# Edge MLP of a four-layer GNN: source rows and first gathers ahead of the destination rows, first four half groups in pairs

### Which function is being tuned?

```python
h = jnp.maximum(_layernorm(x), 0.0)
def mish(x): return x * jnp.tanh(jax.nn.softplus(x))
edge_feat = jnp.concatenate([h[src], h[dst], edge_attr], axis=-1)   # 512 + 512 + 64
a = mish(edge_feat @ W1 + b1)
messages = mish(a @ W2 + b2)
agg = segment_sum(messages, dst)
u = mish(jnp.concatenate([h, agg], axis=-1) @ W3 + b3)
x = x + layernorm(h + (u @ W4 + b4)) * gamma + beta
```

### What does the change do?

In `edge_tables` all five blocks of source rows are made before the five of destination rows, on TensorE, ScalarE and VectorE; the casts of W2 are spread over the source blocks. The clearing of `total` and the first sixteen gathers move from `edge_mlp_pass` into the GpSimd program of `edge_tables`, behind a semaphore for the stored table. In `edge_mlp_pass` the steps of units 0 and 1, then of 2 and 3, are interleaved on ScalarE and VectorE, and `hot_rows(0, 0)` moves ahead of them.

```diff
-def edge_mlp_pass(pg, table_src, by_dst, w_attr, w_attr_rest, w2, later, total):
+def edge_mlp_pass(pg, table_src, by_dst, w_attr, w_attr_rest, w2, later, gathers, total):
...
-            nc.gpsimd.memset(total[:, :, :], 0.0).then_inc(cleared, 1)
-            for g in range(RING):
-                gather_rows(g, g)
-                for k in range(TG):
-                    gather(g, g, k)
             for n in range(AHEAD - 1):
                 low_of_first(n, n // 2, n % 2)
...
-            for n in range(AHEAD):
+            for n in range(0, AHEAD, 2):
                 for one in (grow1, square1, log1, share1):
-                    if one != share1 or n < AHEAD - 1:
-                        one(n, n % 2)
+                    for u in range(2):
+                        if one != share1 or n + u < AHEAD - 1:
+                            one(n + u, u)
...
-            dve.wait_ge(cleared, 1)
             for g in range(2):
                 hot_columns(g, g)
                 block_rows(g, g)
-            for n in range(AHEAD):
-                clamp1(n, n % 2)
-                if n < AHEAD - 1:
-                    final1(n, n // 2, n // 2, n % 2)
+            hot_rows(0, 0)
+            for n in range(0, AHEAD, 2):
+                for u in range(2):
+                    clamp1(n + u, u)
+                for u in range(2):
+                    if n + u < AHEAD - 1:
+                        final1(n + u, n // 2, n // 2, u)
             hot_columns(2, 0)
             block_rows(2, 0)
-            hot_rows(0, 0)
...
+class EdgeGathers:
+    def __init__(self, pg, ctx):
+        self.got = pg.sb("e_got", [P, RING * TG, 2 * D], BF16, ctx)
+        self.idx = pg.sb("e_idx", [P, RING, TG], U32, ctx)
+        self.sems = gather_sems(pg, ctx, "e", RING)
+    def rows(self, pg, pool, g, r):
+        pool.sem_inc(self.sems["passed"], 1)
+        pg.nc.gpsimd.tensor_copy(self.idx[:, r, :], pg.src_row[:, bass.ds(g * TG, TG)])\
+            .then_inc(self.sems["idx_copied"], 1)
+        pool.wait_ge(self.sems["idx_copied"], g + 1)
+        pool.sem_inc(self.sems["passed"], 1)
...
         def _(pe):
...
             for b in range(NB):
                 if b >= 2:
                     pe.wait_ge(src_taken, b - 1)
-                    pe.wait_ge(to_taken, b - 1)
                 accumulate(nc, src_ps[b % 2][0:BN, :], ...).then_inc(src_made, 1)
+            for b in range(NB):
+                if b >= 2:
+                    pe.wait_ge(to_taken, b - 1)
                 accumulate(nc, dst_ps[b % 2][0:BN, :], ...).then_inc(to_made, 1)
...
         def _(pool):
-            nc.gpsimd.memset(w_attr_rest[HID:P, :], 0.0)
+            nc.gpsimd.memset(w_attr_rest[HID:P, :], 0.0).then_inc(cleared, 1)
+            pool.wait_ge(cleared, 1)
+            nc.gpsimd.memset(total[:, :, :], 0.0).then_inc(cleared, 1)
+            pool.wait_ge(cleared, 2)
+            pool.wait_ge(table_stored, 16 * NB)
+            for g in range(RING):
+                gathers.rows(pg, pool, g, g)
+                for k in range(TG):
+                    gathers.gather(pg, table, g, k)
...
                 sp.dma_start(table[nodes_of(b), :], rows[:, b, :, :].rearrange("p a d -> p (a d)"))\
-                    .then_inc(stored, 16)
-            sp.wait_ge(stored, 16 * (2 + NB))
+                    .then_inc(table_stored, 16)
+            sp.wait_ge(stored, 16 * 2)
+            sp.wait_ge(table_stored, 16 * NB)
```

More of the change, by code:

```diff
@@ L1500, in edge_mlp_pass @@
     bias2 = later.bias2
+    got, sems = gathers.got, gathers.sems
     with ExitStack() as ctx:
-        got = pg.sb("e_got", [P, RING * TG, 2 * D], BF16, ctx)
-        idx = pg.sb("e_idx", [P, RING, TG], U32, ctx)
         hot = pg.sb("e_hot", [P, 2 * TG, P], BF16, ctx)
@@ L1517, in edge_mlp_pass @@
         sum_ps = [ctx.enter_context(nc.psum_tensor(f"e_sum_ps{n}", [P, D], FP32)) for n in range(2)]
-        sems = gather_sems(pg, ctx, "e", RING)
-        (cleared, hot_ready, scattered, hotT_ready, dst_ready, pre_ready, grown1, clamped1, act1_chain, den1_ready,
+        (hot_ready, scattered, hotT_ready, dst_ready, pre_ready, grown1, clamped1, act1_chain, den1_ready,
          mish1_ready, low1, two_ready, two_biased, grown2, clamped2, act2_chain, den2_ready, mish2_ready,
@@ L1522, in edge_mlp_pass @@
             ctx.enter_context(nc.semaphore(f"e_{n}")) for n in (
-                "cleared", "hot_ready", "scattered", "hotT_ready", "dst_ready", "pre_ready", "grown1", "clamped1",
+                "hot_ready", "scattered", "hotT_ready", "dst_ready", "pre_ready", "grown1", "clamped1",
                 "act1_chain", "den1_ready", "mish1_ready", "low1", "two_ready", "two_biased", "grown2",
@@ L1566, in _ @@
         def _(pool):
[L1567 to L1580, removed]
             def low_of_first(n, r, u):
@@ L1597, in body @@
                     if u == 0:
-                        gather_rows(g + RING, r)
-                    gather(g + RING, r, 2 * u)
-                    gather(g + RING, r, 2 * u + 1)
+                        pool.wait_ge(pre_ready, 2 * (g + RING) + 2)
+                        gathers.rows(pg, pool, g + RING, r)
+                    gathers.gather(pg, table_src, r, 2 * u)
+                    gathers.gather(pg, table_src, r, 2 * u + 1)
                 low_of_second(n, u)
-            nc.gpsimd.memset(total[:, :, :], 0.0).then_inc(cleared, 1)
-            for g in range(RING):
-                gather_rows(g, g)
-                for k in range(TG):
-                    gather(g, g, k)
             for n in range(AHEAD - 1):
@@ L2050, in layer2, with gather, edge_tables @@
         out_rows(pg, later, total)
-def edge_tables(pg, later, table, by_dst, w_attr, w_attr_rest, w2):
+class EdgeGathers:
[9 more added lines that the diff above has]
+        pool.sem_inc(self.sems["passed"], 1)
+    def gather(self, pg, table, r, k):
+        pg.nc.gpsimd.indirect_dma_start(
+            out=self.got[:, r * TG + k, :], out_offset=None, in_=table,
+            in_offset=bass.IndirectOffsetOnAxis(ap=self.idx[:, r, k:k + 1], axis=0))\
+            .then_inc(self.sems["arrived"][r * TG + k], 16)
+def edge_tables(pg, later, table, by_dst, w_attr, w_attr_rest, w2, gathers, total):
     nc = pg.nc
@@ L2063, in edge_tables @@
         turn_ps = ctx.enter_context(nc.psum_tensor("dst_turn_ps", [P, 2, P], FP32))
-        dst_made, dst_taken, src_made, src_high, src_taken, to_made, to_taken, to_high, w_high, stored = (
+        dst_made, dst_taken, src_made, src_high, src_taken, to_made, to_taken, to_high, w_high, stored, table_stored, cleared = (
             ctx.enter_context(nc.semaphore(f"tables_{n}"))
             for n in ("dst_made", "dst_taken", "src_made", "src_high", "src_taken", "to_made", "to_taken", "to_high",
-                      "w_high", "stored"))
+                      "w_high", "stored", "table_stored", "cleared"))
         spans = [(0, P), (P, NT - P)]
@@ L2087, in _ @@
             nc.scalar.copy(w_attr[:, :], later.attr[:, :]).then_inc(w_high, 1)
-            for f in range(4):
-                nc.scalar.copy(w2[:, 0, f, :], later.big[:, 2, f, :]).then_inc(w_high, 1)
             for b in range(NB):
+                if b < 4:
+                    nc.scalar.copy(w2[:, 0, b, :], later.big[:, 2, b, :]).then_inc(w_high, 1)
                 act.wait_ge(src_made, b + 1)
                 nc.scalar.copy(rows[:, b, 0, :], src_ps[b % 2][0:BN, :]).then_inc(src_high, 1)
+            for b in range(NB):
                 act.wait_ge(to_taken, b + 1)
@@ L2111, in _ @@
                                         ALU.subtract).then_inc(src_taken, 1)
+                if b < 4:
+                    dve.wait_ge(w_high, b + 2)
+                    nc.vector.tensor_tensor(w2[:, 1, b, :], later.big[:, 2, b, :], w2[:, 0, b, :], ALU.subtract)
+            for b in range(NB):
+                dve.wait_ge(to_made, b + 1)
+                nc.vector.tensor_tensor(x_dst[:, b, :], dst_ps[b % 2][0:BN, :], later.bias1[:, :],
+                                        ALU.add).then_inc(to_taken, 1)
                 if b >= 1:
@@ L2115, in _ @@
                                             ALU.subtract)
[L2116 to L2121, removed]
             dve.wait_ge(to_high, NB)
@@ L2335, in layer3 @@
             w2 = pg.sb("w2", [P, 2, 4, D], BF16, edges)
-            edge_tables(pg, later, table, by_dst, w_attr, w_attr_rest, w2)
-            edge_mlp_pass(pg, table, by_dst, w_attr, w_attr_rest, w2, later, total)
+            gathers = EdgeGathers(pg, edges)
+            edge_tables(pg, later, table, by_dst, w_attr, w_attr_rest, w2, gathers, total)
+            edge_mlp_pass(pg, table, by_dst, w_attr, w_attr_rest, w2, later, gathers, total)
         node_tail(pg, later, total)
```

### What does the profiler show before the change?

One profiled execution on the slowest core, in us unless ns is written; L12 is line 12 of the kernel. 1 busy time (PEld: TensorE's weight loads), 2 busy tenths in 40 slices (PEclk: granted clock), 3 DMA queues, 4 the chain that ended last, 5 costly groups with the idle time before them and its releaser, 6 DMA issues. The chain is left out here.

```text
span 2547.9 us, 41760 instructions
## 1 busy us (share of the span) xinstructions
PE 2123.1 (83%) x11339; PEld 1128.3 (44%) x11339; DVE 1846.7 (72%) x3713; ACT 1461.4 (57%) x2268; POOL 1223.8 (48%) x1051
## 2 busy tenths in 40 slices
PE   0668188878798994999999998689999999999975
PEld 0334066653465562443343444245555554555422
DVE  8669988871333333888888887289999999999823
ACT  1569589940211221433333343189999999999932
POOL 0671066620574002333333330368888888888730
PEclk9769699988899995999999998899999999999988
DMA  3310010001323323432233340323222222222100
GB/s 138 121 26 5 0 50 0 0 0 37 90 56 98 97 86 123 138 85 84 85 84 84 85 84 1 112 81 100 74 70 82 74 70 74 75 77 74 29 0 20
DMA packets 81547, 170.20 MB, mean 67 GB/s; under 512 B 17362, under 2 KB 43205, under 8 KB 80433
## 3 DMA queue, kind: packets, MB, share of 16 engines
q0 software_dynamic: 35840, 98.88, 14.5%
q1 hardware_dynamic: 45608, 70.25, 8.3%
HBM read 144.93 MB, written 23.98 MB: 66 GB/s over the span
## 5 line engine op out<-in xcount | busy, mean ns | idle before, releaser
L805 PE MATMUL e_two_ps<-w,e_first 128*128 128x512 bf16 x1408 | 420.3, 380 | 0.0
L524 POOL DMA_INDIRECT sorted_records<-edge_record,slot_row x160 | 207.9, 1299 | 189.0 <-POOLq L649 125.1
L805 PE MATMUL e_two_ps<-w,e_first_low 128*128 128x512 bf16 x704 | 267.3, 380 | 0.0
L1402 ACT ACTIVATE u_msg<-u_t,slot_record 128x128 f32<-128x128 f32 x528 | 173.0, 391 | 158.6 <-DVE u_t L1441 150.8
L1585 POOL TENSOR_TENSOR e_first_low<-e_first 128x1024 bf16<-128x1024 f32 x88 | 249.2, 2832 | 23.4 <-DVE e_first L1776 23.4
L1590 POOL TENSOR_TENSOR e_msg_low<-e_act 128x1024 bf16<-128x1024 f32 x88 | 225.8, 2566 | 56.2 <-DVE e_act L1788 55.4
L566 PE MATMUL pairs_ps<-cell_high,src_hot 128*128 128x144 bf16 x1180 | 166.9, 228 | 88.3 <-POOL cell_rest L584 52.1
L1367 PE MATMUL u_sum_ps<-u_msg,u_hot 128*125 128x512 f32 x352 | 194.2, 634 | 39.3 <-DVE u_msg L1458 33.8
L1577 POOL DMA_INDIRECT e_got<-src_table,e_idx x176 | 186.2, 1058 | 70.3 <-issue 35.6
L1321 POOL DMA_INDIRECT u_got<-up_table,u_idx x176 | 168.9, 960 | 76.6 <-issue 42.6
L805 PEld LDWEIGHTS e_two_ps<-w,e_first 128*128 128x128 bf16 x1408 | 134.4, 98 | 148.6 <-issue 2.7
(11 more groups left out here) (330 smaller groups left out, 5334.0 us busy)
## 6 DMA issues: line engine op xcount, KB each, us to landing
conv_w<-in_L_gnn_basis_dram SPq DMA_DIRECT2D x8, 1024.0 KB
sorted_records<-pairs SPq DMA_DIRECT2D x5, 1408.0 KB, 10.9
edge_record<-in_edge_floats_dram SPq DMA_DIRECT2D x2, 3125.0 KB
later_w<-in_L_gnn_W_dram SPq DMA_DIRECT2D x6, 1024.0 KB
attr_parts<-h SPq DMA_DIRECT2D x22, 256.0 KB, 2.1
e_attrT<-attr_parts SPq DMA_DIRECT2D x44, 128.0 KB
e_dst_all<-dst_row SPq DMA_DIRECT2D x44, 125.0 KB
pairs<-in_edge_floats_dram SPq DMA_DIRECT2D x1, 3125.0 KB
```

Source lines behind the costliest of these rows:

```text
L524: pg.nc.gpsimd.indirect_dma_start(out=pg.sorted, out_offset=bass.IndirectOffsetOnAxis(ap=pg.slot_row[:, j:j + 1], axis=0), in_=pg.edge_rec ...
L805: last = nc.tensor.matmul(out, lhsT, rhs, start=(n == 0), stop=(n == len(pairs) - 1))
L1402: last = nc.scalar.activation(msg[:, k, (2 + m) * MUL:(3 + m) * MUL], t2[:, k % 2, :], ACT.Copy, scale=pg.record[:, bass.ds(t, 1), Y + 1 + m])
```

### What were the times without the change?

| what | value |
|---|---|
| time, median of 3 runs (range) | 2549.53 us (2548.49 to 2549.91) |
| the profiled execution: own time, span | 2549.68 us, 2547.9 us |
| PE / DVE / ACT / POOL busy | 2123.1 / 1846.7 / 1461.4 / 1223.8 us |
| 1588.0 to 1628.1 us (tables): PE busy, granted clock | 36.69 us, 0.94 |
| 1628.1 to 1643.9 us: PE busy, granted clock, GB/s | 0.00 us, 0.56, 187 |
| 1643.9 to 1664.0 us: PE busy, granted clock | 14.84 us, 0.75 |
| 1664.0 to 1690.0 us: PE busy, granted clock | 22.58 us, 1.00 |
| 1690.0 to 2400.0 us: PE busy, granted clock | 704.77 us, 1.00 |
| first exp of unit 0 on ACT, start | 1648.31 us |
| one ACT step of 128x1024, one DVE step of 128x1024 | about 1.15 us, 1.22 us |
| first two loads of `e_attrT` and `e_dst_all`, issued | 1628.25 to 1630.2 us |
| first `e_hotT` on DVE, started behind its load | 1632.29 us |

### What did the forecast say?

TensorE was taken to bound the edge pass, so only its start counted: -1.4 us at the tables, +4 for the pairs and +1 for the clock gave +3.6 us. Forecast 2553 us, between 2545 and 2559.

### Did it help?

Run time stayed within half a per cent, up by 0.48%.

| | before | changed |
|---|---|---|
| time, median of 8 runs each | 2549.19 us | 2560.19 us |
| range | 2545.06 to 2550.95 | 2559.03 to 2564.44 |
| ratio, 95% interval | | 1.0048 (1.0037 to 1.0059) |

The changed kernel is slower by 11.0 us at the medians. Its profiled execution took 2565.73 us (span 2564.0), 5.5 us over its median: it reached the tables 3.5 us later than the kernel before (1593.07 against 1589.54), and the tail behind the edge pass took 97.7 us against 94.0.

A forecast was written before the change was run, and what follows sets the result against it.

The forecast's parts named there:

- 1.4 us won at the tables: Start of the edge pass: of 14 us won by earlier source rows, about 1.4 remain at the first matmul.
- 4 lost by the pairs: First four units of the edge pass: 33 us from first matmul to unit 4's first layer, before 28.9.
- 1 lost by the clock: Start of the edge pass: longer TensorE idle times may lower its clock, costing another 1 us.
- the sum for the tables: Tables' block: gathers start near 1613, take 23 us, hold it until about 1636; first matmul about 1642.5 against 1643.9.
- the saturated loop: Edge pass from 1690 to 2400 us: TensorE busy 704.8 of 710, so +3.6 us at the start reaches the end.
- The three terms of the forecast: Tables, pairs and clock at the edge pass's start: -1.4 + 4 + 1 = +3.6 us.
- The way to the other side: Block ends earlier, clock stays up, pairs free; gathers win some 6 us: 2543.5 us; faster by over 0.2% had 0.14.

The follow-up runs named there:

- the tables' part alone: The changed kernel with the first four units back in order on ScalarE and VectorE, hot rows behind them; early tables and sixteen gathers kept: 2564.09 us, ratio 1.0020.
- the pairs alone: The kernel before with only units 0 and 1, then 2 and 3, interleaved and `hot_rows(0, 0)` ahead; tables and gathers as before: 2567.53 us, ratio 1.0039.

### Why was the prediction right in its direction and wrong in its size?

The kernel became slower by 11.0 us (2549.19 to 2560.19, ratio 1.0048); 2553 us was forecast, within 2545 to 2559, as the sum of 1.4 us won at the tables, 4 lost by the pairs and 1 lost by the clock. The measured median lies 1.2 us above that range. The direction held for the forecast time only: the chances put 0.50 on a time within 0.2% of the old one and 0.36 on slower by more than that.

In this part the tables' start is the first instruction of `edge_tables` on GpSimd; a unit is half of a group of 512 edges; the tail is what follows the edge pass and starts with transposes on TensorE. Stretches are those of one profiled execution for each kernel.

The main cause is shown in two parts. First, the block of the tables cannot end before GpSimd has issued its sixteen gathers and leaves it. It lasts 51.5 us in place of 38.6, 12.9 more; from its end to the first matmul of the edge pass it is now 5.8 us in place of 15.8, because the source rows are already there. So the first matmul comes 57.4 us after the tables' start in place of 54.4: 3.0 us lost. With the tables' part alone the kernel took 2564.09 us against 2559.2 for the kernel before on that chip, ratio 1.0020. With only four of the sixteen gathers in that block and the first units in order, the first matmul came after 43.4 us and the kernel took 2545.28 us against the same 2559.2, ratio 0.9954. Second, the pairs put 4.9 us between the first matmul and the first layer of unit 4, and 5.9 us between it and the end of the edge pass (815.9 against 810.0). With the pairs alone the kernel took 2567.53 us against 2559.2, ratio 1.0039. Added to the kernel with four early gathers, they took 6.4 us from the first matmul to the tail (809.7 to 816.1); it then took 2543.79 us against 2548.78 on another chip, and the ratio rose from 0.9954 to 0.9989. The two parts, 3.0 and 5.9 us, make 8.8 of the 11.0 us at the medians, unrounded. No stretch of the profile that the change touches holds the rest; the interval of the ratio reaches from 9.4 to 15 us.

Point by point:

- That the tables' source rows would be stored in half the time, with the last store some 14 us earlier, was right. The gathers were to start 23.5 us after the tables' start; they started after 24.4, because the store took 3.8 us to land.
- That the sixteen gathers would take 23 us and so hold the block past its old end was right: they took 23.4, the first four of them 6.1 in place of 5.7.
- The step that failed is the sum for the tables, "about 1.4 us are left". It had the block end with the last gather's issue, and put nothing for the way from there to the next block. In the changed kernel the next block starts 3.7 us later. With a clearing of 2.25 us put behind the gathers it still started only 4.0 us after the last gather, so this is not a fixed time behind GpSimd's last instruction. A wait for the gathers' transfers, which take 3.7 us from issue to landing, fits both; it is not shown directly. With the 0.9 and the 0.4 us above, and 5.8 us from there to the first matmul where the sum left 6.5, this turns 1.4 us won into 3.0 us lost. (The text of the sum says 5.6 us for that last piece, but 1636 and 1642.5 are 6.5 apart.)
- That the pairs lose, because the matmuls of unit 2 ran under the steps of unit 1 before and lie bare now, was right: the product of unit 0, which frees the tile for unit 2, started 9.4 us after the first exp in place of 5.9. The steps were counted within a microsecond: 4 us expected to unit 4, 4.9 measured. With units 0 and 1 in order and only units 2 and 3 paired, unit 4 came 30.7 us after the first matmul, with both pairs 34.0, in order 28.9. By these single executions the first pair is the dearer one.
- The term of 1 us for the clock came out at the right size, but this was luck. The matmuls of unit 4 did fall to the low clock, yet they did so with the tables' part alone as well (granted clock 0.50), and there the time from the first matmul to the tail was unchanged at 810.0 us. What the changed kernel lost behind unit 4, 1.0 us, is not shown to be the clock's. In five kernels with a pair it is 781.2 to 783.6 us from unit 4 to the tail, in three without 780.6 to 781.1.
- That the saturated loop hands a late start on to the end was right: in all eight kernels it is 781 to 784 us from unit 4 to the tail.

The three terms of the forecast thus measured +3.0, +4.9 and +1.0 us, where -1.4, +4 and +1 were written. The way to the other side that was named, no cost in the pairs and 6 us from the gathers, did not come about. A gain did lie in a different kernel: with four early gathers and units in order it was about 12 us (0.0046 of 2559.2).

### What carries over to other kernels?

Work moved ahead into an earlier block is not free there: the block ends when its last engine leaves. For gathers issued by GpSimd, allow for their flight as well as their issue. Move only as much as fits in front of the block's old end; four gathers of sixteen did here, and no number between was tried. Before interleaving the steps of two tiles to fill an engine, look at what a third tile gains from the first one's early end: two PSUM tiles in order already had the matmuls of unit 2 under the steps of unit 1, and the pair took that overlap away to fill gaps of 1.3 to 2.6 us on ScalarE in the kernel before.

### What did the runs show of the hardware?

- With gathers in flight the next block began 3.7 to 4.0 us after GpSimd's last gather, and of 2.25 us of GpSimd's own work placed in that time all but 0.3 us was hidden.
- An index copy and four gathers of 128 rows of 2 KB took 5.7 to 5.8 us to issue in the edge pass of the kernel before, and in three of the four groups in the tables' block of the changed one. Its first group, beside the matmuls of the tables, took 6.1, with 1.33 us for the second gather in place of 0.95.
- The matmuls of unit 4 fell to the low clock behind a gap of 3.40 us in one execution (tables' part alone) and kept the high clock behind one of 3.42 us in another (the kernel before). The matmuls of 512 columns start 0.43 us apart at the lower of the two levels and 0.22 us apart at the higher (1666.01 to 1666.44, and 1655.18 to 1655.40 in the changed kernel). The Trainium skill, "TensorE: Matmul & The Clock Gate", section "Wait — 56ns, not 53.3ns?", gives 426.7 and 215.7 ns for them; the trace agrees.
